# A transformer block with experts on one core: score banks used in turn, and the last shared turn in another order

**Profiler page.** The page is one execution under the profiler, slowest core; times in us unless marked ns, Lnnn a source line. Parts: engine busy times, 40 slices in busy tenths (PEclk is TensorE's granted clock), DMA queues, the critical chain, the costliest instruction groups (busy, mean ns, idle before and its releaser), DMA issues. The chain is left out here.

```text
span 1440.0 us, 29602 instructions
## 1 busy us (share of the span) xinstructions
PE 1144.8 (79%) x9888; PEld 639.3 (44%) x9937; DVE 898.2 (62%) x1851; ACT 753.7 (52%) x1212; POOL 424.7 (29%) x547
## 2 busy tenths in 40 slices
PE   3348788888888887888877741899999579997996
PEld 1224345354444443444434320444444267775774
DVE  4563466766657666575635333766666877774885
ACT  1525466465674664746635431334334157775774
POOL 4126302203122032131220201110010367765674
PEclk8568999899999999998979865899999789998999
DMA  4061430524405324244142122245335267766773
GB/s 154 29 175 37 113 104 17 178 74 103 131 32 155 111 69 134 62 132 133 28 137 75 54 96 94 96 140 197 134 117 184 68 173 235 247 197 181 234 243 123
DMA packets 85020, 179.88 MB, mean 125 GB/s; under 512 B 11617, under 2 KB 34401, under 8 KB 81892
## 3 DMA queue, kind: packets, MB, share of 16 engines
q1 hardware_dynamic: 66260, 117.84, 26.8%
q0 software_dynamic: 18704, 61.33, 13.7%
HBM read 110.57 MB, written 71.63 MB: 127 GB/s over the span
## 5 line engine op out<-in xcount | busy, mean ns | idle before, releaser
L850 DVE TENSOR_REDUCE mx<-ps_s 128x2 f32<-128x256 f32 (+3 forms) x256 | 209.6, 819 | 141.5 <-PE ps_s L1024 140.5
L652 ACT ACTIVATE pT<-ps_s,escale 128x1024 f32<-128x1024 f32 (+3 forms) x256 | 203.5, 795 | 177.3 <-PE ps_s L1055 176.5
L1022 PE MATMUL ps_s<-big 96*128 96x384 f16 (+3 forms) x512 | 138.8, 322 | 64.8 <-DVE mx L850 40.4
L1053 PE MATMUL ps_s<-big 101*128 101x256 f16 (+3 forms) x512 | 138.6, 322 | 41.1 <-DMA big<-mT 21.2
L482 POOL TENSOR_TENSOR parts<-qk,parts 128x512 f16<-128x512 f32 x64 | 74.5, 1164 | 200.8 <-ACT parts L612 200.7
L2086 PE MATMUL f_ps<-f_xgT,big 128*128 128x128 f16 x1872 | 122.8, 224 | 10.0 <-ACT f_xgT L1581 7.8
L1918 DVE COPY big<-f_ew 128x1024 int32 (+1 forms) x156 | 109.9, 707 | 24.8 <-issue 13.1
L2086 PEld LDWEIGHTS f_ps<-f_xgT,big 128*128 128x128 f16 x1872 | 112.9, 101 | 11.1 <-issue 10.7
L2098 PE MATMUL f_ps<-big,f_gp 128*128 128x512 f16 x468 | 115.5, 383 | 0.9 <-DVE f_gp L1924 0.9
L1022 PEld LDWEIGHTS ps_s<-big 96*128 96x128 f16 x512 | 52.0, 103 | 138.7 <-DVE mx L850 73.4
L1024 PE MATMUL ps_s<-maskb,identb 128*128 128x128 bf16 x512 | 108.6, 231 | 0.0
(11 more groups left out here) (303 smaller groups left out, 2122.5 us busy)
## 6 DMA issues: line engine op xcount, KB each, us to landing
big<-qk_rows SPq DMA_DIRECT2D x96, 256.0 KB, 5.2
qk_rows<-parts SPq DMA_DIRECT2D x64, 256.0 KB, 5.6
token_rows<-x2row SPq DMA_DIRECT2D x32, 264.0 KB, 2.1
token_rows<-f_ring SPq DMA_DIRECT2D x8, 1056.0 KB, 5.2
h_rows<-h SPq DMA_DIRECT2D x8, 1024.0 KB, 4.4
wstage<-h_rows SPq DMA_DIRECT2D x8, 1024.0 KB, 8.1
h_rows<-wstage SPq DMA_DIRECT2D x32, 256.0 KB, 4.3
f_ring<-token_rows SPq DMA_DIRECT2D x8, 1024.0 KB, 6.8
```

Of the source, the lines that this page charges most:

```text
L652: nc.scalar.activation(pT[:, k % 2, 2 * q:2 * q + 2, 0:w], ps_s2[:, :, 0:w], ACT.Exp, scale=escale[:, 0:1]).then_inc(p_ready[0], 1)
L850: nc.vector.tensor_reduce(mx[:, g % 2, i, 2 * q:2 * q + 2], ps_s1[:, :, 0:(i + 1) * P], axis=AX, op=ALU.max).then_inc(s1_read[0], 1)
L1022: nc.tensor.matmul(ps_s1[:, e, 0:(i + 1) * P], QS[0:KPARTS, g, j, i * P:(i + 1) * P], KS[0:KPARTS, g, j, 0:(i + 1) * P], start=True, stop= ...
L1053: nc.tensor.matmul(ps_s2[:, e, 0:w], KS[0:KPARTS + MROWS, g, j, s * P:(s + 1) * P], QS[0:KPARTS + MROWS, g, j, s * P:N], start=True, stop= ...
```

**Old kernel.**

| what | value |
|---|---|
| median of 3 runs | 1443.7 us (1435.59 to 1445.45) |
| profiled execution | 1441.87 us, span 1440.0 us |
| TensorE matmuls busy, whole span | 1144.8 us (79%) |
| VectorE, ScalarE, GpSimd busy | 898.2, 753.7, 424.7 us |
| 400 to 600 us: TensorE, VectorE, ScalarE busy | 170.01, 131.40, 123.65 us |
| row maxima (L850), 256 in all | 411 ns (256 elements a partition) to 1226 ns (1024) |
| exponentials (L652), 256 in all | 467 ns (256) to 1138 ns (1024) |

**Reference program.**

```python
h = tok(x)                    # embedding, causal conv, softmaxed position terms: (8, 512, 512)
def attn(x):                  # 16 heads of 32, causal
    q, k, v = bitlinear(x, w_qkv)          # 8-bit rows, ternary weights
    a = softmax(where(causal, q @ k.T * 32**-0.5, NEG))
    return bitlinear(a @ v, w_proj)
def ffn(x):                   # 8 experts, the two best for each token
    top, idx = top_k(x @ gate_w, 2)
    gates = scatter(softmax(top), idx)
    h = gelu(einsum('nd,edh->neh', x, w1) + b1)
    routed = einsum('ne,ned->nd', gates, einsum('neh,ehd->ned', h, w2) + b2)
    return routed + gelu(x @ shared_w1 + shared_b1) @ shared_w2 + shared_b2
h = h + attn(layernorm(h))
h = h + ffn(layernorm(h))
```

**Patch.** Scores of both sets are cut into 12 units for each group of four heads in place of 8 pairs: the two narrower widths put both heads into one bank, the two wider ones take one bank for each head, and the units use the two banks in turn. In the last shared turn the ranks and slots come first, both multiplications of the first place matrices are on VectorE, and the placement matmuls stand ahead of the fourth block of second matmuls, in another bank. The rows `h1t` and `xT` change places in the ring, and three of the early gathers wait for the sums. In every turn the gate pieces come one step earlier. A store of the cleared `base` is added ahead of the loads of the feed-forward phase.

```diff
+        def units(k, q, long):
+            first = k // NT * UNITS + ((0, 4, 8, 10) if long == 0 else (0, 2, 4, 8))[k % NT]
+            if k % NT in (long, long + 1):
+                return [(first + 2 * q + e, [2 * q + e]) for e in range(2)]
+            return [(first + q, [2 * q, 2 * q + 1])]
...
-                until(act, s2_ready, b, 2 * k + q + 1)
-                nc.scalar.activation(pT[:, k % 2, 2 * q:2 * q + 2, 0:w], ps_s2[:, :, 0:w], ACT.Exp,
-                                     scale=escale[:, 0:1]).then_inc(p_ready[0], 1)
+                for u, heads in units(k, q, 0):
+                    until(act, s2_ready, b, u + 1)
+                    nc.scalar.activation(pT[:, k % 2, heads[0]:heads[-1] + 1, 0:w],
+                                         ps_s2[:, u % 2, 0:len(heads) * w].rearrange("p (e n) -> p e n", n=w), ACT.Exp,
+                                         scale=escale[:, 0:1]).then_inc(p_ready[0], 1)
...
-                if not (at_start(b) and g == 0 and i == 0 and q == 0):
-                    until(pe, s1_read, b, 8 * g + 2 * i + q)
-                for e in range(2):
-                    j = 2 * q + e
-                    nc.tensor.matmul(ps_s1[:, e, 0:(i + 1) * P], QS[0:KPARTS, g, j, i * P:(i + 1) * P],
+                w = (i + 1) * P
+                for u, heads in units(NT * g + i, q, 2):
+                    if not at_start(b) or u >= 2:
+                        until(pe, s1_read, b, u - 1)
+                    for e, j in enumerate(heads):
+                        nc.tensor.matmul(ps_s1[:, u % 2, e * w:(e + 1) * w], QS[0:KPARTS, g, j, i * P:(i + 1) * P],
...
-        h1t = ring_all[:, NT * C:2 * NT * C].rearrange("p (i c) -> p i c", i=NT)
-        xT = ring_all[:, 2 * NT * C:3 * NT * C].bitcast(F16).rearrange("p (k a n) -> p k a n", k=KT, a=2)
+        h1t = ring_all[:, 2 * NT * C:3 * NT * C].rearrange("p (i c) -> p i c", i=NT)
+        xT = ring_all[:, NT * C:2 * NT * C].bitcast(F16).rearrange("p (k a n) -> p k a n", k=KT, a=2)
...
+            sp.dma_start(rows_dram[(B - 1) * N:B * N, HALF:2 * HALF].rearrange("(i p) c -> p i c", p=P), base
+                         ).then_inc(b1_loaded, 16)
...
-            nc.gpsimd.tensor_scalar(hi_hot[:, 0:TT, 0, :], place, part[:, 0:1], None, ALU.mult).then_inc(hi_step, 1)
...
             for m in range(AHEAD - 1):
+                if m == 2 * NT * C // (2 * HALF):
+                    until(pool, base_done, B, 0)
                 gather_rows(0, m)
...
+                if last:
+                    positions()
+                lows(0)
+                gates(b, step, first)
+                lows(1)
+                gate_pieces(b, step)
+                lows(2)
+                lows(3)
+                if last:
+                    hi_place(0)
+                    until(dve, h1_loaded, b, 16)
+                    running(b, 0)
+                    lo_place(0)
+                    running(b, 1)
+                    until(dve, e_loaded, b, 32)
+                    expert_maxima(b, row)
+                    tokens(0)
+                    running(b, 2)
+                    expert_top(b)
+                    running(b, 3)
+                    expert_scales(b, row)
+                    experts()
+                    expert_lows(b, row)
+                    return
...
+                if last_turn:
+                    ranks()
                 for f in range(FS):
...
                 for i in range(NT):
-                    if i == 1:
+                    if i == 3 and last_turn:
+                        place(0)
+                    if i == (3 if last_turn else 1):
                         until(pe, e_max, b, 1)
```

More of the change, by code:

```diff
@@ L177, in attention_phase @@
         w_ready = sem("w_ready")
+        UNITS = 12
         def signal(name, per, giver):
@@ L219, in attention_phase @@
         stacked = [signal("stacked0", 16 * 6, "sp"), signal("stacked1", 16 * 6, "sp")]
-        s1_ready = signal("s1_ready", 32, "pe")
-        s1_read = signal("s1_read", 32, "dve")
+        s1_ready = signal("s1_ready", G * UNITS, "pe")
+        s1_read = signal("s1_read", G * UNITS, "dve")
         mm_ready = signal("mm_ready", G, "pool")
@@ L225, in attention_phase @@
         m_stacked = signal("m_stacked", 16 * G * HG, "sp")
-        s2_ready = signal("s2_ready", 32, "pe")
-        p_ready = signal("p_ready", 32, "act")
+        s2_ready = signal("s2_ready", G * UNITS, "pe")
+        p_ready = signal("p_ready", G * UNITS, "act")
         pv_done = signal("pv_done", 16, "pe")
@@ L355, in load_ahead @@
                 if k == 0:
-                    until(sp, s2_ready, B - 1, 32)
+                    until(sp, s2_ready, B - 1, G * UNITS)
                     for dst, src in ahead_loads:
@@ L376, in stack @@
                 if not at_start(b):
-                    until(sp, s2_ready, b - 1, 16 * (half + 1))
+                    until(sp, s2_ready, b - 1, 2 * UNITS * (half + 1))
                 for st, w, order in ((QS, 0, (0, 0, 1)), (KS, 1, (0, 1, 0))):
@@ L495, in group_at @@
             def group_at(b, g, back):
-                until(pool, s1_read, b, 8 * g + 8)
+                until(pool, s1_read, b, UNITS * (g + 1))
                 m = mx[:, g % 2, :, :]
@@ L848, in maxima_at @@
                     until(dve, mm_ready, b, g - 1)
-                until(dve, s1_ready, b, 8 * g + 2 * i + q + 1)
-                nc.vector.tensor_reduce(mx[:, g % 2, i, 2 * q:2 * q + 2], ps_s1[:, :, 0:(i + 1) * P], axis=AX,
-                                        op=ALU.max).then_inc(s1_read[0], 1)
+                w = (i + 1) * P
+                for u, heads in units(NT * g + i, q, 2):
+                    until(dve, s1_ready, b, u + 1)
+                    nc.vector.tensor_reduce(mx[:, g % 2, i, heads[0]:heads[-1] + 1],
+                                            ps_s1[:, u % 2, 0:len(heads) * w].rearrange("p (e n) -> p e n", n=w), axis=AX,
+                                            op=ALU.max).then_inc(s1_read[0], 1)
             def scores_at(b, s, q, tail=False):
@@ L1017, in maxima_at @@
                     until(pe, stacked[g // 2], b, stacked[0][1])
-                if not (at_start(b) and g == 0 and i == 0 and q == 0):
-                    until(pe, s1_read, b, 8 * g + 2 * i + q)
-                for e in range(2):
-                    j = 2 * q + e
-                    nc.tensor.matmul(ps_s1[:, e, 0:(i + 1) * P], QS[0:KPARTS, g, j, i * P:(i + 1) * P],
[L1023 to L1026, removed]
+                w = (i + 1) * P
+                for u, heads in units(NT * g + i, q, 2):
+                    if not at_start(b) or u >= 2:
+                        until(pe, s1_read, b, u - 1)
+                    for e, j in enumerate(heads):
+                        nc.tensor.matmul(ps_s1[:, u % 2, e * w:(e + 1) * w], QS[0:KPARTS, g, j, i * P:(i + 1) * P],
+                                         KS[0:KPARTS, g, j, 0:w], start=True, stop=False)
+                        last = nc.tensor.matmul(ps_s1[:, u % 2, e * w + i * P:(e + 1) * w], identb[:, :], maskb[:, 0, :],
+                                                start=False, stop=True)
+                    last.then_inc(s1_ready[0], 1)
             def group_at(b, g, back):
@@ L1048, in scores @@
                     until(pe, m_stacked, b, 16 * HG * (g + 1))
[L1049 to L1057, removed]
+                for u, heads in units(k, q, 0):
+                    if not at_start(b) or u >= 2:
+                        until(pe, p_ready, b, u - 1)
+                    for e, j in enumerate(heads):
+                        nc.tensor.matmul(ps_s2[:, u % 2, e * w:(e + 1) * w], KS[0:KPARTS + MROWS, g, j, s * P:(s + 1) * P],
+                                         QS[0:KPARTS + MROWS, g, j, s * P:N], start=True, stop=False)
+                        last = nc.tensor.matmul(ps_s2[:, u % 2, e * w:e * w + P], identb[:, :], maskb[:, 1, :],
+                                                start=False, stop=True)
+                    last.then_inc(s2_ready[0], 1)
             def values(b, k):
@@ L1062, in values @@
                 w = N - s * P
-                until(pe, p_ready, b, 2 * k + 2)
+                until(pe, p_ready, b, units(k, 1, 0)[-1][0] + 1)
                 if g == 0:
@@ L1268, in ffn_phase @@
         lo_ready = sem("f_lo_ready")
-        hi_step = sem("f_hi_step")
+        hi_ready = sem("f_hi_ready")
         placed = sem("f_placed")
@@ L1454, in _ @@
             in_turns(pool, turn)
-            pool.wait_ge(hi_step, 1)
-            place = hi_hot[:, 0:TT, 1, :]
-            nc.gpsimd.tensor_scalar(hi_hot[:, 0:TT, 0, :], place, part[:, 0:1], None, ALU.mult).then_inc(hi_step, 1)
-            pool.wait_ge(hi_step, 2)
-            nc.gpsimd.tensor_tensor(place, place, lanesb[:, 0:TT].unsqueeze(2).to_broadcast([P, TT, HALF_TILES]),
-                                    ALU.mult).then_inc(hi_step, 1)
             def gather(n):
@@ L1664, in _ @@
             dve.wait_ge(scaled, 2)
-            dve.wait_ge(b1_loaded, 16 * 5)
```

(61 more changed lines are left out.)

**Predicted.** TensorE was taken to set the pace in the attention stage; 1443.7 - 22 (banks) - 7 (last shared turn) + 4 (store) gave about 1419 us. Predicted 1420 us, 8 in 10 between 1404 and 1437.

**Effect.** New time over old: 0.9927, so faster.

The kernel after takes 1435.26 us (median of 20 runs) against 1444.68 us (20 runs), 9.4 us less. The ratio is 0.9927, 95% interval 0.9904 to 0.995: faster, but within 1%. The profiled execution took 1435.59 us, its span is 1433.8 us, 6.2 us under the span of before.

The account below looks back on a forecast made before the run.

Parts of the forecast that it names:

- The alternating score banks: Attention stage: alternating banks shorten TensorE's waits for score-bank reads, 56 us together; 22 us of gain kept.
- Half a microsecond off each of the 68 waits, some 34 us: Attention stage: a wide read takes 1.23 us, so alternating banks take about half a microsecond off each TensorE bank wait.
- keeping 22 of the 34 us: Attention stage: part of some 34 us is handed back through the maxima's transfer and extra reads; 22 us stays.
- The wait for the maxima's transfer: Attention stage: shorter slots leave less time for this transfer, which TensorE already awaits in 17 places, 21.2 us.
- The extra reads (18 us on VectorE, 31 us on ScalarE): Attention stage: 128 more instructions per reader delay other work TensorE needs; about 1457 us; slower given 0.05.
- Last shared turn 7 us: Last shared turn: without GpSimd's part, places first, gathers start some 8 us earlier, stored sums about 5; counted 7 us.
- added store -4 us: Feed-forward start: the 1 MB store precedes three loads the first turn awaits; such a store takes 5.2 us; adds 4 us.
- The named mechanism: Last shared turn: VectorE's small operations need 3.17 and 2.16 us while GpSimd runs a 4.50 us one; second matmuls wait.

**Why the prediction was right in its direction and wrong in its size.**

The forecast was 1420 us, 24 us faster; measured were 1435.26 us, 9.4 us faster, inside the range of 1404 to 1437 but at its slow end and well under half of the gain. It ended within 1% of the kernel before, which the forecast gave 0.27, against 0.68 for more.

- **The main cause.** The alternating score banks, forecast at 22 us, brought little. With the new banks and the old feed-forward phase the kernel took 1443.51 us against 1443.94 (-0.4 us, interval -3.6 to +2.0 us); with the old banks and the new phase it took 1438.7 us (-5.2 us), which leaves 4.2 of the 9.4 us to the banks. TensorE did wait 24.4 us less for them, but in the profiled pair its idle time in the attention stage fell only from 123.2 to 115.5 us, by 7.7 us, because other waits grew, and its matmuls took 3.2 us longer, 623.2 us in place of 620.0. The stage ended 4.5 us earlier.
- **"Half a microsecond off each of the 68 waits, some 34 us".** The mechanism was right and the size too large: TensorE's waits for VectorE's and ScalarE's reads of the score banks fell from 56.0 to 31.6 us, by 24.4 us, 9.6 us less than the sum had.
- **The step that failed: keeping 22 of the 34 us, that is, 12 us for all that is handed back and nothing for the matmuls.** In the profiled pair 16.7 of the 24.4 us were handed back. The wait for the maxima's transfer, which the forecast named, rose from 21.2 to 28.9 us; the wait for the next sequence's rows, which it left out, rose from 19.2 to 22.2 us; other short waits took 6.0 us. Together with the 3.2 us of longer matmuls that leaves 4.5 us. It is not a chance of this pair: from the kernel with only the new feed-forward phase to the one with only the new banks, the bank waits fell by 23.7 us and TensorE's idle time by 4.7 us; between the two kernels with the waits for transfers filled, by 25.5 and 10.8 us.
- **The term put at nothing: TensorE's clock.** The forecast subtracted idle time and left the matmuls their durations. From 200 to 660 us the granted clock was 0.93 after against 0.95 before, and behind a transfer's wait of 2.67 us a 256-column matmul took 0.42 us in place of 0.27. Over whole executions the mean granted clock was 0.900 with the new banks alone against 0.904 before, and 0.903 after against 0.906 with the old banks and the new feed-forward phase; by these means, as an estimate, the lower clock took at most 4 to 6 us of the banks' gain in the usual run. That the waits for transfers bring the clock down was tested by filling TensorE's idle time ahead of them with 21 extra matmuls a sequence: the granted clock from 200 to 660 us rose to 1.00 in both kernels, the kernel after fell by 35.7 us to 1399.57 us and the kernel before by 21.9 us to 1422.04 us, so that 22.5 us lay between them in place of 9.4. A sequence of the loop, 92.3 or 95.4 us after and 92.3 to 94.9 us before, took 88.6 us with the new banks and 89.3 us with the old. The Trainium skill's page "TensorE: Matmul & The Clock Gate" describes, in its part "HAM oscillation — how this bites in real kernels", a kernel whose wait for a transfer behind each tile brings the array back to the lower clock every time. The trace agrees in kind, with the 0.42 and 0.27 us above; the waits of the page's kernel are longer than the 2.67 us here.
- **The extra reads (18 us on VectorE, 31 us on ScalarE) as the way to a slower kernel.** Over-priced and harmless: the maxima grew from 209.6 to 217.2 us of busy time, the exponentials from 203.5 to 223.1, and the filled kernel with all of these reads ran its sequences in 88.6 us.
- **Last shared turn 7 us, added store -4 us: a net of 3 us.** The net was nearly right: 5.2 us as timed, 7.2 us (4.5 to 10.0) by the ratio of the runs. Its parts were each smaller, and the expert stage, which the sum did not name, made up for it. The store costs 2.4 us between the end of attention and the first logits; the turns give 4.5 us and the expert stage 3.4 us, averaged over the traces of three kernels with and three without the new phase. What in the change gives the 3.4 us was not taken apart. The named mechanism shows in the rows: without GpSimd's 4.50 us operation beside them, VectorE's small operations fell from 3.17 and 2.16 us to 0.41 and 0.19 us, the second matmuls of the last turn began at 1121.84 in place of 1128.24 us, and the gathers at 1138.03 in place of 1146.49.

What stays open: how much of the banks' 11 to 17 us (the gap between the two filled kernels without the feed-forward phase's part, by the traces and by the medians) went to the clock in a single run. The profiled execution of the new banks alone ended attention 12 us early, with 4.6 us less of busy time than the kernel with the old banks and the new phase, at a clock of 0.906, where its 12 runs have 0.900 in the mean and a median that did not move, so the share changes from run to run. Open too is what holds a sequence at 88.6 us once the clock is held.

**What to carry to other kernels.**

A sum of waits taken off a TensorE-bound stage is an upper bound. Compare it with the idle time of the whole stage: here 24.4 us of waits were removed and 7.7 us of idle time. Look for the next wait in line (two small transfers took 10.7 us back), and read the granted clock behind each remaining wait of a few microseconds, since the low stretches cost more here than the removed waits: with them gone, attention ended 27.1 us earlier in the kernel before and 33.6 us in the kernel after. Where such a wait cannot be removed, filling it with matmuls into a bank that is free and about to be rewritten can be worth more than removing other waits: 21 a sequence gave 22 to 36 us here. Moving a large elementwise operation from GpSimd to VectorE (4.50 to 0.57 us) also freed the small VectorE operations that ran beside it (3.17 to 0.41 us and 2.16 to 0.19 us).

**What was not expected of the hardware.**

Extra work on the busiest engine made the kernel 2.5% faster (1435.26 to 1399.57 us). In a stage in which TensorE is busy 86% of the time (397.1 of 460 us), a wait of 2.67 us was followed by a stretch at 1.2 GHz (granted clock 0.50 to 0.74 from 356 to 360 us, 1.00 before and behind it), and with them filled no part of 200 to 660 us ran at the lower level. Shortening the other waits did not raise the clock: it went from 0.95 to 0.93 there. In the last shared turn of the kernel before, VectorE's small operations ended within 0.2 us of the GpSimd operation that ran beside them (1124.27 and 1126.90 us against 1124.47 and 1126.85 us).
